# Core C: one transfer for a group's keys, and second-group reads that wait for the first group's landing

## The chip, the cores and the metric

The kernel runs on all eight cores of one Trainium2 chip, in one launch; each core computes an eighth of the batch by itself. The metric is the device time of the slowest core in microseconds. On each core five engines run their own streams in order and meet at semaphores: PE (TensorE, matmuls), DVE (VectorE), ACT (ScalarE), POOL (GpSimd) and SP (SyncE), which here only issues transfers (DMAs). Matmul results go to PSUM, which has eight banks.

## The reference

Two layers, each an attention and a feed-forward part around a residual, on a batch of 32 sequences of 256 tokens by 128:

```
x = x + ga * _L0_attn_ref(layernorm(x)...)   # causal, 8 heads of 64
x = x + gb * _L0_ffn_ref(...)                # two local-attention layers with GEGLU
x = x + ga * _L1_attn_ref(...)               # "core C", below
x = x + gb * _L1_ffn_ref(...)                # SwiGLU on fp4-quantised weights and inputs
```

The change is in the third line, an attention of 16 heads with only 8 numbers each:

```
q = _apply_rope(q, sin, cos)
k = _apply_rope(k, sin, cos)
scores = jnp.einsum('blhd,bshd->bhls', q, k) / math.sqrt(D_HEAD)
weights = jax.nn.softmax(scores, axis=-1)
out = jnp.einsum('bhls,bshd->blhd', weights, v).reshape(B, L, D_MODEL)
return out @ W_o.T
```

## The kernel before

**Lanes and stages.** A core has four sequences, its lanes a, b, c and d (buffers `_0` to `_3`). Each lane goes through stages A (first attention), B0 and B1 (local attention), C (the attention above) and D (feed-forward). The lanes are at different stages at any time: c reaches core C first, then a, b and d. Each lane owns two PSUM banks.

**What sets the order.** `lane_steps(L)` lists a lane's steps. For each engine a string in `TURNS` says from which lane the next steps are taken: "b3 a2" is three steps of lane b, then two of a. Each engine runs through the merged list (`run_program`) and skips the steps it has no part in. So a step can be moved between lanes only by the string, and an instruction that waits holds up all that stands behind it on its engine.

**Core C's scores.** Queries and keys are split into three bf16 parts each, high, middle and low (keys on DVE in `C.split`, queries on POOL), so that bf16 matmuls give the precision of f32. A score is the sum of nine products of parts, laid along the contraction: 9 x 8 = 72 rows of the tile `stacks` (it lies in `front`) hold each query part three times in a row (`24` rows by `3` copies), and the 24 key rows three times over. To bring the parts from token rows into this layout, SP writes them to DRAM (`bounce_q`, `bounce_k`, six writes of 64 KB, `L648`, steps `C.stack 0` to `5`) and reads them back in two groups of eight heads (`C.stack 6` to `9`: queries of group 0, keys of group 0, queries of group 1, keys of group 1). The query read is one transfer of 72 rows (`L658`), whose source repeats every row three times; the key read is three transfers of 24 rows (`L663`). Only group 0's reads wait for the writes (`parts_bounced`); group 1's follow in the queue. All reads of a group, and for group 0 the three rows of ones of `L639`, count on `stack_loaded[g]`, and PE's first scores of a group wait for the full count:

```
STACK_DMAS = [2 + CROWS, 1 + CROWS]          # CROWS = 3
pe.wait_ge(stack_loaded[g][L], 16 * STACK_DMAS[g])
```

**The softmax behind it.** Core C runs per head n: `max n` (PE `L783`, two matmuls, scores) and DVE's row maximum (`L1223`); after eight heads the negative maxima are split into three parts (DVE), turned by PE (`rows`, `L793`), copied by ACT (`L1118`) and put by SP into rows 72 to 74 of `stacks` (`front<-neg_rows`, `L675`, three rows, 12 KB; it counts on `rows_loaded[g]`). `weights n` (PE `L803`) then computes the scores again with the maximum subtracted, ACT takes the exponential, and `values n` (`L820`) multiplies by v. The first `weights` of a group wait for `rows_loaded[g]`.

Of the kernel before, what the change touches and what calls it, by code (L numbers as in the profile page):

```python
# [26 lines left out]
T = 256  # L27
# [4 lines left out]
CHEADS, CDH = 16, 8  # L32
# [3 lines left out]
CGROUP = 8  # L36
# [3 lines left out]
CROWS = 3  # L40
# [173 lines left out]
def in_turns(turns, steps):  # L214

    at = [0] * len(steps)
    for n, runs in enumerate(turns.split()):
# [19 lines left out]
    ),  # L237
    "gpsimd": (
# [13 lines left out]
    ),  # L252
    "tensor": (
# [14 lines left out]
    ),  # L268
    "scalar": (
# [14 lines left out]
    ),  # L284
    "vector": (
# [24 lines left out]
def build(nc, ctx, a, out, n_batch):  # L310
# [196 lines left out]
    def cols_of_weights(core, t):  # L507

        return slice(0, P) if t == 0 else slice(P + first_key(core, t), 3 * P)

    FIRST_PAIR = {"A": 0, "B0": PAIRS, "B1": 2 * PAIRS}
    STACK_DMAS = [2 + CROWS, 1 + CROWS]
    N_PAIRS = 3 * PAIRS

    def fp4_step(dve, k, src, dst, scratch, scales, step_sem, base, n):
# [1099 lines left out]
```

## Time and profile before

| | us |
|---|---|
| three runs | 434.73, 432.38, 434.70 |
| median | 434.7 |
| the profiled execution, its own time | 434.55 |
| its span on the slowest core (core 5) | 432.8 |
| PE busy | 375.2 |
| DVE busy | 336.0 |
| ACT busy | 291.8 |
| POOL busy | 162.9 |

The span runs from the first to the last instruction of a core; 1.75 us of the profiled execution's time lie around it. Shares of busy time are means over stages with different limits: what a wait costs is read at its place, from the chain (which work ended last, followed back) and the timeline of the engine that waits.

### The profile page before, as it was taken

The numbers are of one execution on the slowest core, as the hardware profiler recorded it, in microseconds if no ns is written. First come the engines' busy times: TensorE is split into PE (matmuls) and PEld (weight loads), VectorE is DVE, ScalarE is ACT, GpSimd is POOL, SyncE is SP. The second block draws the span as 40 slices with busy tenths as digits, with TensorE's granted clock in tenths as the row PEclk, the third lists the DMA queues.
The fourth block names the chain that finished last, engine by engine and source line by source line (L and its number), as shares of the span: only waits on it lengthen the run. The fifth ranks groups of instructions, "written<-read, shape, count | busy, mean of one in ns | idle before, by whom it ended". The sixth has DMA issues, their size and how long they took to land.

```text
span 432.8 us, 7879 instructions; the slowest of 8 cores (427.8 to 432.8 us)
## 1 busy us (share of the span) xinstructions
PE 375.2 (87%) x2433; PEld 245.9 (57%) x2433; DVE 336.0 (78%) x1135; ACT 291.8 (67%) x787; POOL 162.9 (38%) x220
## 2 busy tenths in 40 slices
PE   2988999999989899899988979888769899987656
PEld 2655667556656666567655757675545445554334
DVE  4698544797898558887799767799798879796993
ACT  1127989777998998879787898653333558874132
POOL 5002455568579615765168534642033000000000
PEclk9998999999999999999999999999877969999588
DMA  6970000000000000000000002223223500000001
GB/s 162 304 235 0 2 2 2 2 2 0 2 2 1 2 1 2 2 1 2 0 2 0 3 5 84 79 70 95 59 69 99 127 4 3 2 2 2 1 12 36
DMA packets 15452, 15.99 MB, mean 37 GB/s; under 512 B 2110, under 2 KB 13096, under 8 KB 15400
## 3 DMA queue, kind: packets, MB, share of 16 engines
q1 hardware_dynamic: 15412, 15.50, 13.0%
q8 instruction: 20, 0.33, 0.3%
q14 instruction: 20, 0.16, 0.1%
HBM read 13.30 MB, written 2.10 MB: 36 GB/s over the span
## 4 chain that ended last, share of the span: by engine, by line
PE 49%; ACT 19%; DVE 17%; DMA 6%; issue 5%; SPq 3%; POOL 1%; POOLq 0%; DVEq 0%
ACT back L1106 9%; PE banks L894 8%; PE banks L888 7%; PE banks L839 6%; PE banks L871 5%; PE banks L901 4%; PE banks L989 3%; ACT front L1118 3%; PE banks L820 3%; PE banks L803 3%; PE banks L783 2%; DMA front<-bounce_k 2%; SPq L627 2%; ACT L1082 2%; PE banks L857 2%
## 5 line engine op out<-in xcount | busy, mean ns | idle before, releaser
L763 POOL TENSOR_TENSOR back<-back,rz 128x256 f32<-128x256 f32 x96 | 70.4, 755 | 80.6 <-DVE rz L1272 80.6
L1118 ACT ACTIVATE front<-banks 128x512 f32<-128x512 f32 (+3 forms) x116 | 71.0, 642 | 31.5 <-PE banks L894 18.7
L1118 ACT ACTIVATE back<-banks 128x512 f32<-128x512 f32 (+1 forms) x120 | 57.1, 496 | 35.5 <-PE banks L803 17.4
L1257 DVE CUSTOM_DVE_ANT_0 back<-banks,masks 128x128 f32<-128x128 f32 x192 | 52.6, 330 | 29.1 <-PE banks L839 28.9
L1106 ACT ACTIVATE back<-back,bias,qk_rn 128x128 f32<-128x128 f32 (+1 forms) x128 | 64.9, 512 | 1.3 <-DVE bias L1266 1.2
L717 POOL TENSOR_TENSOR rstd<-rstd,minus_half 128x2 f32<-128x2 f32 x24 | 16.7, 697 | 126.0 <-DVE rstd L1330 125.7
L894 PE MATMUL banks<-wqkv_b,shifted 128*128 128x512 f32 x96 | 50.0, 616 | 2.3 <-DVEq L1397 1.9
L1223 DVE TENSOR_REDUCE neg_c<-banks 128x2 f32<-128x512 f32 x64 | 41.2, 683 | 7.9 <-PE banks L783 7.6
L723 POOL TENSOR_TENSOR back<-back 128x512 f32<-128x512 f32 x32 | 40.5, 1273 | 11.7 <-DVE back L1393 11.3
L839 PE MATMUL banks<-front 64*128 64x128 f32 (+2 forms) x384 | 40.8, 333 | 3.9 <-DVE negmax L1257 2.0
L871 PE MATMUL banks<-front 128*64 128x128 f32 (+2 forms) x384 | 37.6, 320 | 2.2 <-ACT front L1118 1.9
L871 PEld LDWEIGHTS banks<-front 128*64 128x64 f32 x384 | 23.3, 136 | 21.8 <-ACT front L1118 12.6
L839 PEld LDWEIGHTS banks<-front 64*128 64x128 f32 x384 | 26.0, 188 | 15.3 <-issue 12.8
L783 PE MATMUL banks<-front 72*128 72x256 bf16 x128 | 25.5, 301 | 8.0 <-DVE neg_c L1223 4.2
L857 PE MATMUL banks<-ident,back 128*128 128x128 f32 x96 | 27.1, 282 | 3.9 <-issue 1.7
L901 PE MATMUL banks<-hT,early 128*128 128x256 f32 x96 | 27.0, 429 | 3.3 <-DVE front L1350 2.6
L1106 ACT ACTIVATE back<-back,negmax 128x128 f32<-128x128 f32 x64 | 28.2, 447 | 1.3 <-DVE negmax L1257 1.2
L803 PE MATMUL banks<-front 75*128 75x256 bf16 x128 | 24.7, 283 | 2.5 <-ACT back L1118 1.7
L901 PE MATMUL banks<-hT,w 128*128 128x256 f32 (+1 forms) x96 | 25.2, 403 | 2.0 <-ACT front L1182 1.2
L858 PE MATMUL banks<-ident,back 128*128 128x128 f32 x96 | 26.2, 273 | 0.0
L859 PE MATMUL banks<-ident,back 128*128 128x128 f32 x96 | 26.2, 273 | 0.0
L1388 DVE TENSOR_TENSOR back<-banks,xpos 128x512 f32<-128x512 f32 x32 | 21.8, 682 | 3.5 <-ACT front L1159 3.3
(153 smaller groups left out, 772.9 us busy)
## 6 DMA issues: line engine op xcount, KB each, us to landing
front<-bounce_q SPq DMA_DIRECT2D x8, 288.0 KB
front<-bounce_k SPq DMA_DIRECT2D x24, 96.0 KB
wqkv_b<-in_wqkv_b SPq DMA_DIRECT2D x2, 768.0 KB
early<-in_wqkv_a SPq DMA_DIRECT2D x3, 256.0 KB, 6.8
bounce_q<-back SPq DMA_DIRECT2D x12, 64.0 KB, 1.6
bounce_k<-back SPq DMA_DIRECT2D x12, 64.0 KB
w<-in_w SPq DMA_DIRECT2D x2, 341.0 KB
normed<-in_x SPq DMA_DIRECT2D x4, 128.0 KB, 3.8
```

Source lines behind the costliest of these rows:

```text
L723: g.tensor_tensor(qk_cos[L][:, u, :], qk_cos[L][:, u, :], qk_sin[L][:, u % 2, :], ALU.add).then_inc(rotary_sum[L], 1)
L763: last = g.tensor_tensor(weights, weights, rz[L][:, two, t:t + 1].broadcast_to([P, 2, cols.stop - cols.start]), ALU.mult)
L803: last = mm(ps(L, name)[:, s * T:(s + 1) * T], k[0:CSTACK, h, s * P:(s + 1) * P], q[0:CSTACK, h, :], start=True, stop=True)
L839: last = mm(ps(L, f"S{p}.{a}")[:, cols_of(core, t)], qT[L][rows, c, t * P:(t + 1) * P], kT[L][rows, c, first_key(core, t):(t + 1) * P], st ...
L857: tp(turned[:, 0:P], weights[:, 0:P], ident[:])
L871: last = mm(acc[DH * a:DH * (a + 1), s * P:(reach, T)[s]], v_ab[L][:, s, 2 * c + a, :], probsT[L][:, a, s * reach:(reach, reach + P)[s]], ...
L894: mm(ps(L, name)[:, 0:w.shape[-1]], src[:, t * P:(t + 1) * P], w, start=True, stop=True).then_inc(sem_filled(L, name), 1)
L901: last = mm(ps(L, name)[0:w.shape[-1], col:col + T], w, src, start=True, stop=True)
L1106: last = f(weights, weights, ACT.Exp, scale=scale, bias=shift[:, b, t:t + 1], accum_out=z[L][:, b, t:t + 1])
L1118: f(dst, src, func).then_inc(sem_taken(L, name), 1)
L1223: v.tensor_reduce(neg_c[L][:, C_ORDER[n], :], ps(L, name).rearrange("p (t n) -> p t n", t=NT), AX_X, ALU.max, negate=True).then_inc(sem_ta ...
L1257: last = v.tensor_tensor_reduce(pair_probs[L][:, b, mine], ps(L, name)[:, cols_of(core, t)], masks[:, 0 if core == "A" else 1, mine], -1.0 ...
```

## The change

The code of `C.stack` moves into a function. The keys of a group are read by one transfer, whose source has the 24 rows under a leading step of three copies; group 1's reads wait for `stack_loaded[0]`, the landing of group 0 (and of the rows of ones). The counts per group fall to 3 and 2.

```diff
-    STACK_DMAS = [2 + CROWS, 1 + CROWS]
+    STACK_DMAS = [3, 2]
...
+    def stack_transfer(eng, mine, split_step, L, n):
+        if n < len(C_PARTS):
+            done, w, m = C_PARTS[n]
+            if w != mine:
+                return
+            eng.wait_ge(split_step, done)
+            rows = bounce_q[L][m] if w == 0 else bounce_k[L][:, m]
+            eng.dma_start(rows, parts[L][:, w, m, :]).then_inc(parts_bounced[w][L], 16)
+            return
+        g, w = divmod(n - len(C_PARTS), 2)
+        if w != mine:
+            return
+        cols = slice(CGROUP * T * g, CGROUP * T * (g + 1))
+        if g == 0:
+            eng.wait_ge(parts_bounced[w][L], 16 * CROWS)
+        else:
+            eng.wait_ge(stack_loaded[0][L], 16 * STACK_DMAS[0])
+        if w == 0:
+            rows = bounce_q[L].rearrange("m d h n -> (m d) (h n)")[:, cols].unsqueeze(1).broadcast_to(
+                [CROWS * CDH, CROWS, CGROUP * T])
+        else:
+            rows = bounce_k[L].rearrange("d m h n -> (d m) (h n)")[:, cols].unsqueeze(0).broadcast_to(
+                [CROWS, CROWS * CDH, CGROUP * T])
+        eng.dma_start(stacks[L][0:C_DATA, w, CGROUP * g:CGROUP * (g + 1), :], rows).then_inc(stack_loaded[g][L], 16)
...
-                if g == 0:
-                    sp.wait_ge(parts_bounced[w][L], 16 * CROWS)
...
-                rows = bounce_k[L].rearrange("d m h n -> (d m) (h n)")[:, cols]
-                for part in range(CROWS):
-                    sp.dma_start(stacks[L][CROWS * CDH * part:CROWS * CDH * (part + 1), w, heads, :],
-                                 rows).then_inc(stack_loaded[g][L], 16)
+                stack_transfer(sp, 0, q_split_step[L], L, n)
+                stack_transfer(sp, 1, k_split_step[L], L, n)
```

All strings of `TURNS` are written anew; two runs of the one for SP:

```diff
-        "b3 a2 b2 a5 b2 a b a2 b a b2 a c a b2 a2 b2 a5 b a b a2 b3 a3 c b3 a7 b a b a8 b a24 b a2 b a7 b c a c a16 "
+        "a b a4 b a2 b a5 b c a7 b a7 b a3 b a6 b a9 b a2 b a9 b a3 b a10 b a4 c a5 b a16 c a b a13 b5 c2 b d b c b2 "
```

Much of this only shifts steps in which an engine has no part. The steps that do something move by at most 2 places on SP and POOL, 6 on PE, 5 on ACT and 7 on DVE. On SP 109 transfers become 93. In the listings below `L622`, `L641`, `L681`, `L789`, `L799` and `L809` of the changed kernel are `L648`, `L658`/`L663`, `L675`, `L783`, `L793` and `L803` of the kernel before.

SP, from lane b's reads to lane d's first writes, before; `neg_rows_2` is lane c's second group, `neg_rows_0` lane a's first:

```order
L658 DMA front_1<-bounce_q_1 72x1x2048 [waits parts_bounced0_1,k_split_step_1]
L663 DMA front_1<-bounce_k_1 24x2048 [waits parts_bounced1_1,k_split_step_1]
L663 DMA front_1<-bounce_k_1 24x2048 x2
L658 DMA front_1<-bounce_q_1 72x1x2048 [waits k_split_step_1]
L663 DMA front_1<-bounce_k_1 24x2048 [waits k_split_step_1]
L663 DMA front_1<-bounce_k_1 24x2048 x2
L675 DMA front_2<-neg_rows_2 3x16x128 [waits taken0_2]
L648 DMA bounce_q_3<-back_3 128x256 [waits q_split_step_3,k_split_step_3]
L675 DMA front_0<-neg_rows_0 3x16x128 [waits taken0_0]
L648 DMA bounce_k_3<-back_3 8x16x256 [waits k_split_step_3]
```

The same place after the change:

```order
L641 DMA front_1<-bounce_q_1 72x1x2048 [waits parts_bounced0_1,k_split_step_1]
L641 DMA front_1<-bounce_k_1 72x1x2048 [waits parts_bounced1_1,k_split_step_1]
L641 DMA front_1<-bounce_q_1 72x1x2048 [waits stack_loaded0_1,k_split_step_1]
L681 DMA front_2<-neg_rows_2 3x16x128 [waits taken0_2]
L641 DMA front_1<-bounce_k_1 72x1x2048 [waits stack_loaded0_1,k_split_step_1]
L681 DMA front_0<-neg_rows_0 3x16x128 [waits taken0_0]
L622 DMA bounce_q_3<-back_3 128x256 [waits q_split_step_3,k_split_step_3]
L622 DMA bounce_k_3<-back_3 8x16x256 [waits k_split_step_3]
```

b's second key read now stands behind c's `neg_rows`, directly ahead of a's and of lane d's writes.

PE around lane d's first scores (`banks_3`), before; `neg_parts_1` are lane b's:

```order
L803 MATMUL banks_2<-front_2 128x256 [waits taken0_2]
L803 MATMUL banks_2<-front_2 128x256
L783 MATMUL banks_3<-front_3 128x256 [waits taken0_3,stack_loaded0_3]
L783 MATMUL banks_3<-front_3 128x256
L793 MATMUL banks_1<-ident_bf,neg_parts_1 48x128 [waits neg_split_step_1,ident_bf_ready,taken0_1]
L783 MATMUL banks_3<-front_3 128x256 [waits taken1_3]
```

After the change:

```order
L799 MATMUL banks_1<-ident_bf,neg_parts_1 48x128 [waits neg_split_step_1,ident_bf_ready,taken0_1]
L789 MATMUL banks_3<-front_3 128x256 [waits taken0_3,stack_loaded0_3]
L789 MATMUL banks_3<-front_3 128x256
L809 MATMUL banks_2<-front_2 128x256 [waits taken0_2]
L809 MATMUL banks_2<-front_2 128x256
```

The turn of lane b's maxima has moved ahead of d's first scores, and a pair of lane c's weights behind them.

## Rows read from the trace of the kernel before

**Rows 1.** The page, parts 1 and 4: busy time; chain that ended last, by engine

```profile
PE 375.2 (87%) x2433; PEld 245.9 (57%) x2433; DVE 336.0 (78%) x1135; ACT 291.8 (67%) x787; POOL 162.9 (38%) x220
...
PE 49%; ACT 19%; DVE 17%; DMA 6%; issue 5%; SPq 3%; POOL 1%; POOLq 0%; DVEq 0%
```

**Rows 2.** Waits: engine, line waited for, us in total, times, longest

```profile
PE banks L783 <- DMA front<-bounce_k: 3.6, 2, 1.9
...
PEld banks L803 <- DMA front<-neg_rows: 1.1, 2, 0.7
```

**Rows 3.** The chain, 290 to 306 us: start, us, what

```profile
296.14 2.22 DMA bounce_k<-back
...
299.26 5.64 DMA front<-bounce_k
```

**Rows 4.** The chain, 330 to 350 us

```profile
336.46 2.19 DMA bounce_k<-back
...
344.59 2.85 DMA front<-neg_rows
...
347.48 0.61 PE banks L803 x2
```

**Rows 5.** Timeline of SP, 296 to 343 us: start, us, queue, line, transfer, count

```profile
296.84 0.85 SPq L658 DMA_DIRECT2D front<-bounce_q  x1
298.43 1.24 SPq L663 DMA_DIRECT2D front<-bounce_k  x3
...
324.59 1.79 SPq L663 DMA_DIRECT2D front<-bounce_k  x3
330.96 0.78 SPq L675 DMA_DIRECT2D front<-neg_rows  x1
```

**Rows 6.** Timeline of PE, 304 to 345 us; in brackets idle before, releaser

```profile
304.94 0.39 PE L783 MATMUL banks<-front 72*128 72x256 bf16 x2 [1.88 <-DMA front<-bounce_k]
...
332.75 0.60 PE L783 MATMUL banks<-front 72*128 72x256 bf16 x4
...
335.01 0.38 PE L803 MATMUL banks<-front 75*128 75x256 bf16 x2
...
341.15 0.81 PE L803 MATMUL banks<-front 75*128 75x256 bf16 x4
343.69 0.39 PE L783 MATMUL banks<-front 72*128 72x256 bf16 x2 [1.74 <-DMA front<-bounce_k]
```

**Rows 7.** The page, parts 3 and 6: the data queue; transfers issued, KB each

```profile
q1 hardware_dynamic: 15412, 15.50, 13.0%
...
front<-bounce_q SPq DMA_DIRECT2D x8, 288.0 KB
front<-bounce_k SPq DMA_DIRECT2D x24, 96.0 KB
```

**Rows 8.** Windows: engines' busy us, granted clock, DMA share of 16, GB/s

```profile
298.50:299.50 1.00, 0.12 (x1) 0.12 (x2) 1.00 (x4) 0.00 (x0) 0.00 (x0) 1.00 0.73 262
301.00:304.90 3.90, 2.06 (x10) 1.40 (x8) 2.70 (x7) 1.19 (x3) 0.00 (x0) 1.00 0.58 162
305.50:308.90 3.40, 3.40 (x11) 2.43 (x12) 2.51 (x9) 0.27 (x1) 0.69 (x1) 0.51 0.14 35
310.00:320.00 10.00, 5.79 (x34) 3.60 (x33) 9.71 (x19) 4.24 (x6) 3.35 (x5) 0.96 0.09 26
312.85:313.42 0.57, 0.57 (x4) 0.38 (x2) 0.56 (x2) 0.56 (x2) 0.00 (x0) 1.00 0.19 43
342.00:345.00 3.00, 1.23 (x9) 0.64 (x10) 1.46 (x3) 0.88 (x3) 0.00 (x0) 1.00 0.78 176
346.50:353.00 6.50, 6.13 (x43) 2.61 (x44) 3.89 (x10) 2.12 (x5) 0.00 (x0) 0.50 0.01 3
350.00:390.00 40.00, 38.71 (x359) 21.89 (x352) 33.27 (x88) 30.52 (x62) 1.39 (x2) 0.96 0.01 3
400.00:425.00 25.00, 15.36 (x45) 9.89 (x46) 23.20 (x49) 5.77 (x20) 0.76 (x1) 0.66 0.02 6
```

More of the change, by code:

```diff
@@ L640, in phase_step @@
             elif phase == "C.stack":
+                n, = args
                 sp.wait_ge(k_split_step[L], 1)
-                n, = args
-                if n < len(C_PARTS):
-                    done, w, m = C_PARTS[n]
-                    sp.wait_ge((q_split_step, k_split_step)[w][L], done)
-                    rows = bounce_q[L][m] if w == 0 else bounce_k[L][:, m]
-                    sp.dma_start(rows, parts[L][:, w, m, :]).then_inc(parts_bounced[w][L], 16)
-                    return
-                g, w = divmod(n - len(C_PARTS), 2)
-                heads, cols = slice(CGROUP * g, CGROUP * (g + 1)), slice(CGROUP * T * g, CGROUP * T * (g + 1))
-                if g == 0:
-                    sp.wait_ge(parts_bounced[w][L], 16 * CROWS)
-                if w == 0:
-                    rows = bounce_q[L].rearrange("m d h n -> (m d) (h n)")[:, cols]
-                    sp.dma_start(stacks[L][0:C_DATA, w, heads, :], rows.unsqueeze(1).broadcast_to(
-                        [CROWS * CDH, CROWS, CGROUP * T])).then_inc(stack_loaded[g][L], 16)
-                    return
-                rows = bounce_k[L].rearrange("d m h n -> (d m) (h n)")[:, cols]
-                for part in range(CROWS):
-                    sp.dma_start(stacks[L][CROWS * CDH * part:CROWS * CDH * (part + 1), w, heads, :],
-                                 rows).then_inc(stack_loaded[g][L], 16)
+                stack_transfer(sp, 0, q_split_step[L], L, n)
+                stack_transfer(sp, 1, k_split_step[L], L, n)
             elif phase == "x_out":
```

119 rows, old and new, of the table TURNS are left out of this document.

## Prediction

> **What bounds the kernel now.** Read the page first: PE is busy 375.2 of 432.8 us, the chain that ended last lies on PE for half of the span, and DVE holds another 17% [rows 1]. So a change to DMAs can only count where PE or DVE stands waiting for a transfer. The view of waits names those places: PE waits for `front<-bounce_k`, the key read that the change edits, 3.6 us in two waits, and its weight load (PEld) for `front<-neg_rows` 1.1 us [rows 2]. Then read the chain and the timeline around the two long waits. At lane a's first scores the chain runs: the last write of a key part to DRAM (2.22 us), the issue of the three key reads, their landing (5.64 us) [rows 3]; `L783` runs at 304.94, after 1.88 us of idle PE [rows 6]. At lane d's first scores the same: `L783` at 343.69 after 1.74 us of idle PE [rows 6], and behind it 2.85 us for `neg_rows` and `L803` at 347.48 [rows 4]. Lanes c and b find their keys there: b's first scores run at 332.75 with no wait [rows 6]. From 350 to 390 PE is busy 38.71 of 40 us, and at the end, from 400 to 425, DVE is busy 23.20 of 25 [rows 8]: a delay put in before 350 has nothing to be absorbed in, and passes to the end.
>
> **What is removed.** Three key reads of 96 KB become one of 288 KB, for 2 groups of 4 lanes: 16 fewer issues [rows 7]. An issue costs SP 0.4 us each (1.24 for three) against some 0.80 for the one large query read [rows 5]. SP is on the chain only where a read follows a landing, so this is worth 0.4 us at each of the two waits, and is in the sums below.
>
> **How wide is the new read?** This decides the case. The three old reads have 24 rows each, and while they and the query read are under way 0.73 of the 16 engines are busy, 11.7 engines, at 262 GB/s, which is 22.4 GB/s each [rows 8]. The other size in the trace is three rows: `in_c_ones`, alone on its way, keeps 0.19 of 16 busy, which is 3.0 engines [rows 8]. The query read lists 24 rows outermost in its source and its three copies inside; the new key read lists the three copies outermost, then 24 rows. Its destination has 72 rows in either case. So the bounds are: 12 engines, as the query read, or 3, as a source of three rows. I take 3, since the outermost step of this source has three entries. The Trainium skill, "DMA: Bandwidth & Descriptors", section "Rules for kernel authors", has this as a general rule: a leading zero-stride broadcast of c copies confines the whole DMA to at most c engines. By that rule the sum would be the one below; by the query read's width it would be the first rival's.
>
> On 3 engines each moves 98.3 KB. Rates of one engine from the windows: 22.4 GB/s as above, 17.5 (162 GB/s on 0.58 of 16), 14.1 (176 on 0.78 of 16) [rows 8]: 4.4, 5.6 or 7.0 us. I take 5.6, the rate of the window in which a's keys land. On 12 engines it would be 1.1 to 1.75 us. Before data moves: 0.8 us of issue, and from the end of an issue to moving data about 0.75 (the query issue ends at 297.69 [rows 5], and from 298.50 the share is 0.73 [rows 8]).
>
> **Term 1, lane a's first keys.** Its writes are unchanged. Issue at 298.43 [rows 5], so 298.43 + 0.8 + 0.75 + 5.6 = 305.6 (4.4 and 7.0: 304.4 and 307.0), against 304.94 now: +0.7 (-0.5 to +2.1). DVE is busy 9.71 of 10 us from 310 to 320 [rows 8], so it is not caught up.
>
> **Term 2, lane a's weights.** In the order of SP the second key read of lane b stands behind c's `neg_rows` and directly ahead of a's. c's issue ends at 331.74 [rows 5]; so b's read moves from 331.74 + 0.8 + 0.75 = 333.3 to 338.9 (337.7 to 340.3). Before, it was out by 326.4 [rows 5]. Now a's `neg_rows`, 12 KB in three rows on one queue behind it, comes after it if it uses the same three engines (no row says which ones; I take it so), at about 339.1. `L803` at 335.01, a's first weights, runs today without a wait [rows 6] and would stall 4.1 us. From there PE has work until 341.96 (341.15 + 0.81 [rows 6]), 6.95 us, so it comes to d's first scores at 346.1. Also a wait is added on SP: b's second reads wait for b's first landing. b's first key read is issued before 324.59 [rows 5], so it lands by 324.59 + 0.75 + 5.6 = 330.9. Queued behind on SP is c's `neg_rows`, which issued at 330.96 [rows 5], so this wait costs nothing; if the landing slips past 331 it delays c and a together.
>
> **Term 3, lane d's first keys.** d's six writes of a part each (128 x 256 in bf16, 64 KB) are issued behind b's read. The key writes have 8 rows, the query writes 128: on eight and sixteen engines they would put 3 x 8 and 3 x 4 KB, 36 KB, on each of the three engines, an estimate of 1.6 us at 22.4 GB/s (2.6 at 14.1). So they land at 338.9 + 1.6 = 340.5, where now the last lands at 338.65 (336.46 + 2.19 [rows 4]). Then 0.05 + 0.8 + 0.75 + 5.6 = 347.7 for the keys, and `L783` there instead of 343.69: +4.1. With the low rates +1.6, with the high ones +7.8. PE reaches the place at 346.1 by term 2, so term 2 is hidden in term 3, not added.
>
> **Moves.** On PE b's neg rows stand just ahead of d's first scores instead of behind, so they don't wait for d's keys; the wait for `neg_rows` before `L803` at 347.48 [rows 4] and its load, of the 1.1 us in all [rows 2], should mostly go: -0.4 (0 to -1.1). The second groups land 3 to 8 us later than before, but a lane's scores of the second group stand about eight heads after its first (b: 332.75 and shortly before 341.15 [rows 6]); b's would land at 338.9, and PE would be there after 344. Other steps of the tables move by a few places in queues that start and end with the same work; I cost them at nothing, covered by PE's own backlog, with 1 us either way in the range.
>
> **Sum**, against the profiled execution (span 432.8 us and 1.75 around it, 434.55; the median of the three runs is 434.7, so the two agree): 0.7 + 4.1 - 0.4 = +4.4, 439.0 us. With all low bounds +0.7, 435.3; with all high ones 2.1 + 7.8 = 9.9, 444.
>
> **Rivals.**
> 1. *The one read goes on 12 engines.* For it: the query read of the same 288 KB does so, and the destination has 72 rows. Then a's keys land by 298.43 + 0.8 + 0.75 + 1.75 = 301.7 and d's by 342.0, and PE waits at neither: -1.88 - 1.74 [rows 6], 430.9. It decides if the key read takes under 3 us. With the stretch at 305.5 to 308.9 at granted clock 0.51 [rows 8] gone too, 1.7 more, 429.3. The Trainium skill, same page and section, speaks for this side as well: many small transfers are to be coalesced into one large one. Against it: the outermost step of three.
> 2. *Three engines, but the lateness is hidden.* If a `neg_rows` transfer uses other engines than the long read, term 2 and the writes' delay vanish; d's keys then come at 338.71 + 0.8 + 0.75 + 4.4 = 344.7, a's at 304.4, and -0.5 + 1.0 - 0.4 leaves 434.6. For it: no row names the engines. Against it: all data transfers go through one queue, q1 [rows 7].
> 3. *The new waits bring the lower clock.* After the waits at 301 to 304.9 and 342 to 344 the granted clock stands at 0.51 and 0.50 (1.2 GHz) in stretches of 3.4 and 6.5 us [rows 8]. A new such stretch behind the stall at 335, 7 us of PE work, would give 3.5 us on top: 442.5.
>
> **How the numbers follow.** Forecast 0.55, rivals 0.15 each. The likeliest time is 439.0, its own range 435.3 to 444. About 1% (4.3 us) is what a measurement of this kernel can tell from no change, so the line to slower is at 439.05: half of the forecast lies above it. Slower: 0.28 of the forecast and rival 3's 0.15, 0.43. Faster by over 1% (under 430.4): rival 1 where the clock gains too, 0.09. Same: 0.48. The range from 430.5 to 444.5 leaves out that faster part and the ends of forecast and rival 3, under 0.2.
>
> **What would show it.** In the page's list of transfers and in the windows: the share of DMA engines while only a key read moves (0.19 by the forecast, 0.75 by rival 1). In the chain: `front<-bounce_k` landing 6 to 8 us after its issue. In the waits: a new PE wait of 3 to 5 us at `L809` (once `L803`) for `neg_rows` of lane a, and 1.5 to 6 us at `L789` (once `L783`) in lane d. The prediction is wrong if key reads land within 3 us, if PE has no wait longer than 2 us at a's first weights, or if the later lateness of d is made good before 390.

## Result: 443.0 us, 2.1% slower

The changed kernel takes 442.98 us (median of five runs, 441.96 to 443.77), 1.021 times the kernel before, 95% interval 1.0173 to 1.0246; it is slower for sure, and whether by more than 2% is open. The forecast was 439.0, in a range from 430.5 to 444.5. The time lies in the range and on the side forecast, but the kernel before, run beside it, has a median of 433.9 us, so the loss is 9.1 us where 4.4 were forecast. In some executions the cores of a die are granted a lower clock and the time is some per cent longer; these are left out of the medians and ratios here, and since the kernel before shows hardly any other beside e4 and e10 to e15, those are read against the other versions and not against it.

The profiled execution took 441.96 us, with a span of 440.2 on its slowest core, core 6, against 432.8 before. Its cores spread from 431.9 to 440.2, where they spread from 427.8 to 432.8 before; the median core loses 6.8 us. The page after, parts 1, 4 and 6 (compare [rows 1] and [rows 7]):

```profile
PE 376.7 (86%) x2433; PEld 247.3 (56%) x2433; DVE 335.0 (76%) x1135; ACT 291.6 (66%) x787; POOL 162.9 (37%) x220
...
PE 50%; ACT 18%; DVE 16%; DMA 8%; issue 3%; SPq 3%; POOL 2%; DVEq 0%; POOLq 0%
...
front<-bounce_k SPq DMA_DIRECT2D x8, 288.0 KB
```

The engines have the same work; the part of DMA in the chain has grown, from 6% to 8%. The waits of PE after (compare [rows 2]):

```profile
PE banks L809 <- DMA front<-neg_rows: 5.9, 2, 4.9
...
PE banks L789 <- DMA front<-bounce_k: 3.9, 2, 2.4
```

The waits for keys that the edit might have removed are still there, and a wait for `neg_rows` has come on top. Two places of the chain, from the stretches 290 to 312 and 320 to 365 us (compare [rows 3] and [rows 4]):

```profile
295.37 2.12 DMA bounce_k<-back
...
297.56 8.32 DMA front<-bounce_k
...
305.93 0.81 PE banks L789 x4
```

```profile
333.60 8.39 DMA front<-neg_rows
...
342.04 0.61 PE banks L809 x2
```

One key read takes 8.32 us from its issue to its landing. Later, a transfer of 12 KB, a's `neg_rows`, takes 8.39 us; before, lane b's took 2.85 [rows 4], and lane a's 2.2 by the trace. What stands ahead of it is seen on SP's timeline, from b's second reads to d's first ones, and below it a few lines of the same place before:

```profile
330.96 0.78 SPq L641 DMA_DIRECT2D front<-bounce_q  x1
331.98 0.77 SPq L681 DMA_DIRECT2D front<-neg_rows  x1
332.85 0.70 SPq L641 DMA_DIRECT2D front<-bounce_k  x1
333.60 0.74 SPq L681 DMA_DIRECT2D front<-neg_rows  x1
334.43 2.37 SPq L622 DMA_DIRECT2D bounce_q<-back  x1
336.90 0.66 SPq L622 DMA_DIRECT2D bounce_k<-back  x1
337.65 2.55 SPq L622 DMA_DIRECT2D bounce_q<-back  x2
340.29 1.29 SPq L622 DMA_DIRECT2D bounce_k<-back  x2
342.88 0.80 SPq L641 DMA_DIRECT2D front<-bounce_q  x1
343.77 0.73 SPq L641 DMA_DIRECT2D front<-bounce_k  x1
```

```profile
331.85 0.41 SPq L648 DMA_DIRECT2D bounce_q<-back  x1
332.31 0.77 SPq L675 DMA_DIRECT2D front<-neg_rows  x1
...
338.71 1.24 SPq L663 DMA_DIRECT2D front<-bounce_k  x3
```

b's second key read (332.85) is directly ahead of a's `neg_rows` and of d's writes. The key read of d, which waits for the landing of its key writes, is issued only at 343.77; before, the writes had landed by 338.65 [rows 4], the read was issued at 338.71, and the keys had landed by 343.65. PE's timeline shows what comes of it (compare [rows 6]):

```profile
285.25 0.61 PE L789 MATMUL banks<-front 72*128 72x256 bf16 x4 [1.42 <-DMA front<-bounce_k]
```

```profile
305.93 0.81 PE L789 MATMUL banks<-front 72*128 72x256 bf16 x4 [2.44 <-DMA front<-bounce_k]
```

```profile
334.94 0.39 PE L809 MATMUL banks<-front 75*128 75x256 bf16 x2 [1.01 <-DMA front<-neg_rows]
...
342.04 0.61 PE L809 MATMUL banks<-front 75*128 75x256 bf16 x2 [4.94 <-DMA front<-neg_rows]
...
352.42 0.39 PE L789 MATMUL banks<-front 72*128 72x256 bf16 x2
```

From top to bottom: c's first scores (before, they found their keys and ran at 283.60), a's first scores, c's second weights, a's first weights, d's first scores. a's first weights start 7.0 us later than before (335.01 [rows 6]), d's first scores 8.7 us later (343.69). Windows of the same core (compare [rows 8]):

```profile
300.20:301.60 1.40, 1.14 (x5) 1.04 (x6) 1.30 (x7) 0.48 (x1) 0.00 (x0) 1.00 0.00 0
301.80:305.20 3.40, 1.69 (x9) 1.01 (x7) 2.19 (x5) 1.35 (x4) 0.00 (x0) 1.00 0.19 77
340.00:344.00 4.00, 1.97 (x10) 1.41 (x11) 0.73 (x2) 1.06 (x2) 0.00 (x0) 0.54 0.33 99
344.00:348.00 4.00, 4.00 (x21) 2.63 (x19) 3.22 (x5) 2.41 (x5) 0.00 (x0) 0.50 0.31 87
...
351.00:351.60 0.60, 0.31 (x3) 0.02 (x1) 0.60 (x2) 0.48 (x1) 0.00 (x0) 1.00 0.05 20
351.60:352.40 0.80, 0.75 (x5) 0.41 (x5) 0.80 (x2) 0.61 (x2) 0.00 (x0) 1.00 0.00 0
```

The first two are from a's key read, with nothing else on its way: at first nothing moves, then a share of 0.19, three of 16 engines. The third holds the end of the stall and what follows, the fourth lies behind it: a granted clock of 0.50 (1.2 GHz) with PE fully busy. The last two show the end of d's key read: its last update of the semaphore stands at 351.60 in the trace, 0.8 us before PE comes to d's first scores. So the chain, which runs from a's `neg_rows` through PE at half clock, holds no key read of d.

### The profile page after: what moved, and what is told of

It reads as the page before. It is cut to its first block, busy times and chain, and to the rows that moved or that the text cites. A ratio compares the mean times of both kernels' runs of the same rounds, so it can differ in the third digit from the quotient of the medians.

```text
span 440.2 us, 7871 instructions; the slowest of 8 cores (431.9 to 440.2 us)
## 1 busy us (share of the span) xinstructions
PE 376.7 (86%) x2433; PEld 247.3 (56%) x2433; DVE 335.0 (76%) x1135; ACT 291.6 (66%) x787; POOL 162.9 (37%) x220
## 4 chain that ended last, share of the span: by engine, by line
PE 50%; ACT 18%; DVE 16%; DMA 8%; issue 3%; SPq 3%; POOL 2%; DVEq 0%; POOLq 0%
PE banks L900 10%; ACT back L1112 8%; PE banks L894 6%; PE banks L877 5%; PE banks L845 5%; PE banks L826 4%; PE banks L907 4%; DMA front<-bounce_k 4%; PE banks L789 3%; ACT front L1124 3%; PE banks L809 3%; PE banks L995 3%; SPq L652 2%; DMA front<-neg_rows 2%; ACT back L1124 2%
## 5 line engine op out<-in xcount | busy, mean ns | idle before, releaser
L845 PE MATMUL banks<-front 64*128 64x128 f32 (+2 forms) x384 | 39.6, 328 | 4.3 <-DVE negmax L1263 1.8
L789 PE MATMUL banks<-front 72*128 72x256 bf16 x128 | 27.2, 323 | 9.1 <-DVE neg_c L1229 5.1
L809 PE MATMUL banks<-front 75*128 75x256 bf16 x128 | 26.3, 297 | 8.0 <-DMA front<-neg_rows 5.9
L1151 ACT ACTIVATE hT<-banks,mod_t 128x256 f32<-128x256 f32 x12 | 6.8, 564 | 27.4 <-PE banks L894 24.8
```

Source lines behind the costliest of these rows:

```text
L789: last = mm(ps(L, name)[:, t * T:(t + 1) * T], q[0:C_DATA, h, t * P:(t + 1) * P], k[0:C_DATA, h, :], start=True, stop=True)
L809: last = mm(ps(L, name)[:, s * T:(s + 1) * T], k[0:CSTACK, h, s * P:(s + 1) * P], q[0:CSTACK, h, :], start=True, stop=True)
L845: last = mm(ps(L, f"S{p}.{a}")[:, cols_of(core, t)], qT[L][rows, c, t * P:(t + 1) * P], kT[L][rows, c, first_key(core, t):(t + 1) * P], st ...
```

## The experiments

Theory W: the one read is narrow, three engines, so it is late itself and holds up what is queued behind it. Rival T: the wait on SP and the new turns cost the time.

**e1: three key reads in the changed kernel.** Turns and wait stay.

```diff
-    STACK_DMAS = [3, 2]
+    STACK_DMAS = [5, 4]
...
+        elif True:
+            rows = bounce_k[L].rearrange("d m h n -> (d m) (h n)")[:, cols]
+            for part in range(CROWS):
+                eng.dma_start(stacks[L][CROWS * CDH * part:CROWS * CDH * (part + 1), w, CGROUP * g:CGROUP * (g + 1), :],
+                              rows).then_inc(stack_loaded[g][L], 16)
+            return
```

> The changed kernel with its new order and its wait, but a group's keys read again by three transfers of 24 rows. Theory W (the one read is narrow: it keeps 3 of 16 DMA engines busy and holds up what is queued behind it): the keys land about 5 us after their issue, PE's wait of 4.9 us for neg_rows at a's first weights is gone, and the time is that of the kernel before or a little less, 431 to 435 us. Rival T (the wait on group 0's landing and the new turns cost the time): 440 to 444 us, as the changed kernel.

Measured: 432.92 us, 0.9958 of the kernel before (0.9935 to 0.9982). Its longest waits on PE's timeline:

```profile
302.94 0.61 PE L795 MATMUL banks<-front 72*128 72x256 bf16 x4 [1.35 <-DMA front<-bounce_k]
...
342.63 0.39 PE L795 MATMUL banks<-front 72*128 72x256 bf16 x2 [2.38 <-DMA front<-bounce_k]
```

No wait at a's first weights. The one narrow read costs 442.98 - 432.92 = 10.1 us (2.5% by the two ratios to the kernel before); the rest of the change gains 0.4%, 1.8 us. Rival T falls.

**e2: the one read in the kernel before.** Old turns, no wait.

> The kernel before, in its own order and without the wait, with the one key read in place of the three. Theory W: slower than the changed kernel, since now the second key read follows the first one at once and 2 x 8 us of narrow reads stand ahead of c's and a's neg_rows: 444 to 452 us, with PE waits for neg_rows over 5 us. Rival T: 433 to 437 us.

Measured: 445.69 us, 1.0265 (1.0233 to 1.0297). The size is as W has it, the place is not: the long waits are for keys, 4.1 us at the longest, and those for `neg_rows` 1.7.

```profile
PE banks L782 <- DMA front<-bounce_k: 7.6, 2, 4.1
```

They stand at c's and a's first scores. The interval overlaps with that of the changed kernel, so whether the other edits soften the narrow read is not shown.

**e3: the wait alone in the kernel before.**

```diff
                 if g == 0:
                     sp.wait_ge(parts_bounced[w][L], 16 * CROWS)
+                else:
+                    sp.wait_ge(stack_loaded[0][L], 16 * STACK_DMAS[0])
```

> The kernel before with the wait alone: group 1's reads wait for group 0's landing, three key reads of 24 rows. Theory W: 432 to 436 us, no change, as the second group is needed over 10 us later. Rival T (the wait holds up what stands behind it on SP, the neg_rows): 437 to 442 us.

Measured: 436.73 us, 1.0061 (1.0034 to 1.0087). W had expected no change; in the old order the wait costs 0.6%. The two longest waits on PE's timeline are at c's and at b's first weights:

```profile
311.30 0.61 PE L806 MATMUL banks<-front 75*128 75x256 bf16 x2 [3.95 <-DMA front<-neg_rows]
...
350.09 0.61 PE L806 MATMUL banks<-front 75*128 75x256 bf16 x2 [1.93 <-DMA front<-neg_rows]
```

At the first of them, a's second reads, held back by the wait, are now issued right ahead of c's `neg_rows`, SP's timeline of e3:

```profile
302.81 0.80 SPq L661 DMA_DIRECT2D front<-bounce_q  x1
303.72 1.99 SPq L666 DMA_DIRECT2D front<-bounce_k  x3
305.75 0.27 SPq L639 DMA_DIRECT2D front<-in_c_ones  x1
306.07 0.81 SPq L678 DMA_DIRECT2D front<-neg_rows  x1
```

In the changed kernel the turns put c's `neg_rows` ahead of a's second key read.

**e10: the new turns with three key reads and no wait.**

> The new turns alone: the changed kernel with three key reads per group and without the wait on group 0's landing. Theory F (in the new order the wait is free, since SP's next work comes later anyway): as with the wait, 432 to 434.5 us. Rival G (the wait costs 0.6% here too, as it did alone in the old order): 429 to 431.5 us.

Measured: 433.51 us (432.95 to 434.02) against e1's 432.92 with the wait: in the new order the wait costs nothing that can be seen, theory F.

**e4: the changed kernel without the wait.**

> The changed kernel without the wait: the narrow read of group 1 is issued right behind group 0's. Theory W: b's two narrow reads then run one after the other ahead of c's second neg_rows, which moves the stall from a's first weights to c's; d's writes come out a little earlier or at the same time: 441 to 446 us. Rival H (the wait is part of the loss): 437 to 440 us.

Measured: 444.25 us (442.50 to 445.14). With the wait the times were 441.96 to 443.77. The wait is no part of the loss; whether it saves anything is not shown.

**e5 and e6: one half of the reads narrow.** In e5 group 0's keys are read by three transfers and group 1's by one, in e6 the other way round.

> The changed kernel with group 0's keys read by three transfers of 24 rows, group 1's by the one narrow read. Theory W: c's and a's first keys come in time again, but b's second key read still stands ahead of a's neg_rows and of d's writes: PE still stalls 4 to 6 us at a's first weights, and d's keys land 3 to 4 us earlier than in the changed kernel: 437 to 441 us. Rival N (what counts is that group 0's narrow reads are late themselves): 432 to 435 us.

> The other half: group 0's keys by the one narrow read, group 1's by three transfers. Theory W: no stall at a's first weights, d's writes on time, but each lane's first keys land 8 us after their issue: about 1.6 us late for c, 1 for a, 3 for d: 436 to 440 us. Rival N: 440 to 444 us, as the changed kernel. Rival Q (only the transfers queued behind group 1's read count): 432 to 435 us.

Measured: e5 439.70 us, 1.0133 (1.0099 to 1.0166); e6 438.45, 1.0118 (1.0096 to 1.0141). PE's timelines of e5 (one row) and e6 (two rows):

```profile
339.41 0.61 PE L815 MATMUL banks<-front 75*128 75x256 bf16 x2 [5.39 <-DMA front<-neg_rows]
```

```profile
306.23 1.03 PE L795 MATMUL banks<-front 72*128 72x256 bf16 x4 [2.66 <-DMA front<-bounce_k]
...
347.74 0.61 PE L795 MATMUL banks<-front 72*128 72x256 bf16 x2 [3.33 <-DMA front<-bounce_k]
```

Above e1, group 1's narrow reads cost 6.8 us alone, group 0's 5.5, and both together 10.1 (by the ratios 1.75%, 1.6% and 2.5%), so a part of the two costs overlaps. Both halves of W hold.

**e8: a's `neg_rows` ahead of b's second key read on SP.** Two neighbouring steps in the string for SP change places.

> The changed kernel with one exchange on SP: a's neg_rows are issued ahead of b's second key read instead of behind it. Theory D (lane d's first keys bind, at 351.6 in the changed kernel's trace, 0.8 us before PE comes to them): the 4.9 us wait at a's first weights goes, but PE then waits 6 to 8 us for d's keys: 441 to 443.5 us. Rival S (the stall at a's first weights is the cost): 436 to 439 us.

Measured: 441.56 us, 1.0179 (1.0153 to 1.0205). The chain of e8, 335 to 358 us:

```profile
335.96 6.03 DMA bounce_q<-back
...
342.94 8.03 DMA front<-bounce_k
351.02 0.61 PE banks L789 x2
```

The stall at a's first weights is gone, and a wait of 4.05 us at d's first scores has taken its place: d's write, of 64 KB, took 6.03 us behind the narrow read, then d's own narrow read 8.03. The half clock has moved with it:

```profile
351.00:355.00 4.00, 3.98 (x19) 2.64 (x20) 3.17 (x5) 1.68 (x3) 0.00 (x0) 0.50 0.31 86
```

In the changed kernel the delay of d was hidden behind the stall of a and the slow PE after it; the prediction had it the other way round.

**e7: one transfer that isn't narrow.** The copies are made on the way to DRAM, so that a group's reads are plain reads of 72 rows.

```diff
-            rows = bounce_q[L][m] if w == 0 else bounce_k[L][:, m]
-            eng.dma_start(rows, parts[L][:, w, m, :])
+            rows = (bounce_q[L][m] if w == 0 else bounce_k[L][:, m]).rearrange("c d h n -> (d h) c n")
+            eng.dma_start(rows, parts[L][:, w, m, :].unsqueeze(1).broadcast_to([P, CROWS, T]))
...
+        rows = (bounce_q, bounce_k)[w][L].rearrange("c m d h n -> (c m d) (h n)")[:, cols]
```

> The changed kernel with the three copies made when the parts are written to DRAM (192 KB a write in place of 64), so that a group's keys, and its queries, are one plain read of 72 rows. Still one transfer for the keys, with wait and turns unchanged. Theory W: the key read keeps about 12 engines busy and lands within 3 us of its issue; the writes land 1 to 2 us later; 431 to 436 us. Rival (one transfer of 288 KB is slow whatever its rows): 8 us to landing and 440 to 444 us.

Measured: 432.76 us, 0.9966 (0.9951 to 0.9982). A row of its chain, and a window in which the data of the same read moves (on core 0):

```profile
299.06 4.86 DMA front<-bounce_k
```

```profile
301.40:303.00 1.60, 1.60 (x9) 1.20 (x7) 1.54 (x4) 0.16 (x1) 0.00 (x0) 1.00 0.60 182
```

One transfer of 288 KB with a share of 0.60 lands in 4.86 us, not in 8.32, and not within the 3 that was expected. It is the width that costs, not the size or the number of transfers. **e11**, the same without the wait:

> The plain reads of 72 rows (copies made on the way to DRAM) without the wait on group 0's landing. Theory F: 431.5 to 434 us, as with the wait. Rival G: 429 to 431 us.

Measured: 433.86 us (432.96 to 435.87), not to be told from the 432.76 with the wait.

**e9: a stall filled.** PE's half clock behind the stall was rival 3. In e9 PE works through the wait at a's first weights.

```diff
                 if n % CGROUP == 0:
+                    if (L, n) == (0, 0):
+                        wait_free(pe, L, name)
+                        for fill in range(56):
+                            mm(ps(L, name)[:, 0:T], k[0:C_DATA, h, 0:P], q[0:C_DATA, h, :], start=True, stop=True)
                     pe.wait_ge(rows_loaded[n // CGROUP][L], 16)
```

> The changed kernel with 56 matmuls of no use (72 rows, 128 x 256, about 6 us) on PE ahead of the wait at a's first weights, into the PSUM bank that these weights then overwrite, so that PE is busy through its stall. Theory D: the granted clock stays near 1.0 behind the stall, PE comes to d's first scores 3 to 4 us earlier and waits there for d's keys; at most 1 us is gained: 441.5 to 443.5 us. Rival C (the half clock behind the stall is the missing part of the loss): 438 to 440 us.

Measured: 451.54 us, 1.0424 (1.0381 to 1.0467), but the cores part. On six the fill takes 6.28 us, and they end at 429.5 to 441.4 us; on cores 5 and 7 it takes 12.15 us, and they end at 447.9 and 451.1. One of either kind in the stretch of the fill, core 2 and then core 7:

```profile
336.00:340.00 4.00, 4.00 (x38) 3.29 (x36) 0.93 (x2) 1.14 (x3) 0.00 (x0) 1.00 0.36 119
```

```profile
336.00:340.00 4.00, 3.46 (x28) 1.95 (x29) 2.04 (x4) 1.20 (x2) 0.00 (x0) 0.70 0.39 108
340.00:344.00 4.00, 4.00 (x21) 2.82 (x20) 0.21 (x1) 0.00 (x0) 0.00 (x0) 0.50 0.24 71
```

On core 2 PE came to the fill without an earlier wait for a transfer, and the clock held. On core 7 it had waited 1.71 us for c's `neg_rows` shortly before; the clock fell, and the fill ran at half speed. But core 3 had waited 1.74 us at the same place and its clock held, so what decides is not shown. From the issue of a's `neg_rows`, which stands ahead of the fill, to the end of the span, cores 2, 3, 4 and 6 take 100.1 to 101.3 us, cores 0 and 1 106.4 and 104.0, and the cores of the changed kernel 102.9 to 106.8. Theory D, which gave the clock under a microsecond, falls for the four.

**e13: both stalls filled**, 18 matmuls ahead of c's second weights and 48 ahead of a's first.

> The changed kernel with matmuls of no use ahead of two waits: 18 (about 2 us) ahead of c's second weights and 48 (5.4 us) ahead of a's first weights, each into the PSUM bank that the following matmul overwrites. In the run with the second fill alone the clock fell already at the first of these waits on some cores. Theory C (the half clock behind the stalls makes up 4 us or more of the loss): the granted clock stays near 1.0 from 332 to 352 on all cores, 432 to 438 us. Theory D (d's keys are late anyway, so the clock is worth under 1 us): 441 to 444 us.

Measured: 440.69 to 451.21 us in four executions, not to be told from the changed kernel as a whole. By cores of the profiled run: six between 432.9 and 439.0, on which the clock held through the fills, and two at 448.7 and 448.8 on which it fell during the first. The six have a median of 433.7, the cores of the changed kernel, all of which show the half clock there, 437.9. Most of that difference lies ahead of the fills, though: from the issue of a's `neg_rows` to the end the six take 103.3 to 104.0 us, the cores of the changed kernel 105.3 in the median. Since the fills' own length is in it too, what the clock is worth in the loss isn't settled.

What the lower clock costs in one stretch can be read. From a's first weights to d's first scores, PE takes 7.27 us on each of the twelve cores of e9 and e13 on which the clock held, 10.5 to 11.0 on the four others, and 9.6 to 11.0 on the eight of the changed kernel.

**e12, e14, e15: the wait for d's first keys filled.** In e12 and e15 the edit is made to e1's version, in e14, with 32 matmuls in place of 44, to the kernel before.

```diff
+                if (L, n) == (3, 0):
+                    wait_free(pe, L, name)
+                    for fill in range(44):
+                        mm(ps(L, name)[:, 0:P], ident_bf[:], ident_bf[:], start=True, stop=True)
```

> The version with three key reads, new turns and wait, with 44 matmuls of no use (128 x 128 x 128 in bf16, about 2.4 us) on PE ahead of the wait for d's first keys, which was 2.4 us long there with the granted clock at 0.50 behind it. If the clock stays near 1.0 behind a filled wait, and what follows is bound by PE: 429 to 432 us. If the half clock there is hidden by other waits: 432 to 434 us. If the fill runs past the keys' landing: 434 to 436 us.

> The kernel before with 32 matmuls of no use (1.8 us) on PE ahead of the wait for d's first keys. If the half clock behind that wait (346.5 to 353, 6.5 us at 0.50) costs what its length says, up to 3.2 us less: 431 to 433.5 us. If it is hidden: 433.5 to 435.

> The version of e12 once more, for its ratio to the kernel before: new turns, three key reads, the wait, and the filled wait at d's first keys. 429.5 to 432 us, a ratio of 0.987 to 0.995.

Measured: e12 430.61 us (429.91 to 431.12), e15 430.63 (429.91 to 431.58). e14 rests on one execution, 433.72, so it stays open. The same stretch in e1 (core 5) and in e12 (core 7):

```profile
344.00:348.00 4.00, 4.00 (x26) 2.35 (x30) 3.84 (x10) 1.56 (x3) 0.00 (x0) 0.50 0.47 148
```

```profile
344.00:348.00 4.00, 3.54 (x41) 2.63 (x37) 2.73 (x5) 1.82 (x4) 0.00 (x0) 1.00 0.52 133
```

Behind the filled wait the clock holds, and 2.3 us are gained on e1 (2.9 on e10, which lacks the wait and ran beside e12). This is the fastest version of the study: new turns, three key reads, the wait, and the filled wait. It is 2.8 us below the lowest median of the kernel before (433.4), a difference between runs that did not stand beside each other.

## Why the prediction was half right

- **Width: right.** A share of 0.19 while only the key read moves, and e1, e2 and e7 show that the width is what costs. By the rule cited from the Trainium skill ("DMA: Bandwidth & Descriptors", "Rules for kernel authors") the read goes on at most three engines, and the trace agrees. The other rule of that section, that small transfers are to be coalesced, finds no gain here: 432.76 us with one wide read, 432.92 with three.
- **The step that failed: PE "comes to d's first scores at 346.1", and so "term 2 is hidden in term 3".** Term 2 gave PE the 6.95 us from a's first weights to d's first scores that it took before. It took 10.38 (342.04 to 352.42), at a granted clock of 0.50, where e9 and e13 show 7.27 with the clock held: some 3 us are the lower clock. So PE came to d's first scores at 352.42, after d's keys (351.60; on the eight cores the keys are 0.1 to 2.7 us ahead of PE), and the chain runs through term 2, the stall with the half clock behind it, not through term 3. The sum counted term 3 and put the clock at nothing. It was kept as rival 3, with 3.5 us and a chance of 0.15, although a stall of 4 us was forecast and the windows of before showed the clock at 0.5 behind shorter waits.
- **Term 3, d's keys: place right, size wrong.** By its own figures the term is 347.7 - 343.69 = 4.0, not 4.1. The keys were in at 351.60, 8.0 us later than before: b's second key read was issued at 332.85 instead of 331.74, d's own read only at 343.77, where 340.5 was forecast for the writes, and it took 7.8 us, not 7.15. Two of the writes' issues on SP took over 2 us where one had taken 0.41 before, which the sum didn't have; on five of the eight cores none did, and why is not shown.
- **The read's time: right in the middle, short on the slowest core.** 7.15 us forecast from issue to landing; by the trace the first groups' reads took 6.0 to 9.4 over the eight cores, 7.3 in the median, and 7.6 to 8.3 on the slowest core. The parts of a's read there differ from the forecast: issue 0.74, then nothing until 301.6, 3.3 us after the issue's end where 0.75 was taken, then 77 GB/s on three engines, 25 GB/s each, faster than any rate taken: some 4 us where 5.6 was taken. The two misses partly cancel. The wide reads of e7 landed in 3.6 to 4.9 us, where rival 1 had 3.3.
- **Term 1, a's first keys: +0.7 forecast, +1.0 measured** (305.93 against 304.94), although the read was issued 0.87 us earlier. The same delay at c's first scores was left out: they waited 1.42 us and start 1.65 later (285.25; 283.60 before).
- **Term 2's stall: place and cause right, size short.** 4.1 us forecast, 4.94 measured at a's first weights, and 1.01 more at c's second weights, which the prediction left out; on three other cores 2.3 to 3.1 us of the wait stand there.
- **Moves: -0.4 forecast, -1.8 measured** with the wait and the new turns in e1. Term 2 says that the added wait on SP costs nothing; that holds in the new order only (e10, e3). Where the rest is gained is not shown.
- **Rivals 1 and 2 fall**: no read landed within 3 us, and `neg_rows` did queue behind the long read. What rival 3 describes did happen, but its 442.5 is the measured time within half a microsecond partly by luck: it adds the clock to term 3, while d's keys came in by a path of their own 0.8 us before PE, and e8 shows that without the stall they give nearly the same time.

## What to carry to other kernels

When transfers are merged, look first at the outermost step of the source: a leading repeat of three leaves three DMA engines at work, and what is queued behind pays as well as the reader. Put the repeat inside, or make the copies on the way to DRAM; and order small transfers that an engine waits for ahead of large ones that nobody waits for yet. When a new stall is forecast on PE and the trace shows the lower clock behind stalls of that length, put the clock into the sum.

## What the runs showed that was not expected

Filling a wait of 2.4 us with matmuls of no use kept the granted clock at 1.00 and gained 2.3 us (e12, e15); where the clock had fallen already, the same trick doubled the fill's own length (6.28 and 12.15 us), and the two cores ended at 447.9 and 451.1 us, later than any core of the changed kernel (440.2). A plain read of 72 rows is issued in 0.31 us (e7), where the reads with repeated rows take 0.70 to 0.80:

```profile
298.64 0.31 SPq L636 DMA_DIRECT2D front<-bounce_q  x1
299.06 0.31 SPq L636 DMA_DIRECT2D front<-bounce_k  x1
```

No run tells why, nor why a's key read on the slowest core moved nothing for 3.3 us after its issue; for the other first-group reads of that execution this was at most 2.8.
